# The layer norms of a graph block applied on GpSimd, gelu folded into an eviction, and the side steps placed anew

## What was changed

The bn_aggr of the norms and their apply tiles leave VectorE (but for the first lng): GpSimd works out mean and variance from the bn_stats halves, takes the power, and applies scale, gain and shift. Each norm has buffers of its own. The w1 evictions apply gelu, and the separate gelu pass is gone. The tables that place the steps, the list of steps on bank 6, and the split of evictions between ScalarE and VectorE are new. FINAL_AT is as before.

```diff
-AUX1_LAST = {0: ([], ["pw0", "ln1_stats0"]), 1: (["ln1_stats1"], ["pw1"]), 2: (["ot0"], ["norm", "ln1_relu0"]),
+AUX1_LAST = {0: ([], ["pw0", "ln1_stats0"]), 1: (["ln1_stats1", "ln1_norm"], ["pw1"]), 2: (["ot0"], ["norm", "ln1_relu0"]),
...
 BESIDE = {
-    4: ([], ["h1t0"]), 5: ([], ["h1t1"]), 6: ([], ["g0", "g1", "rt0"]), 7: (["rt1"], []), 8: (["wo0"], []),
-    9: (["wo1"], []), 10: ([], ["ag0a", "ag0b", "ag0c"]), 11: (["ag0"], []), 13: ([], ["ag1a", "ag1b"]),
-    14: ([], ["ag1c", "x2t0"]), 15: (["ag1"], []), 16: (["x2t1"], ["w10"]), 17: ([], ["w11"]), 18: (["w12"], ["w13"]),
-    21: (["w20"], ["w21"]), 22: (["x1t0"], []), 23: (["x1t1", "q0"], []), 24: ([], ["v0"]), 25: (["q1"], ["v1"]),
-    26: (["k0", "k1"], []),
+    5: (["h1t0"], []), 6: (["h1t1", "rt0"], ["g0", "g1"]), 7: (["rt1"], []), 8: (["wo0"], ["wo1"]),
+    10: ([], ["ag0a", "ag0b", "ag0c", "ag0"]), 13: ([], ["ag1a"]), 14: (["x2t0"], []),
+    15: (["ag1b", "ag1c"], ["ag1"]), 16: ([], ["x2t1"]), 18: (["w10", "w11", "w12", "w13"], []), 19: ([], ["w20"]),
+    21: ([], ["w21"]), 22: (["x1t0"], ["x1t1"]), 23: (["q0"], []), 24: (["k0"], ["v0"]), 25: ([], ["v1", "q1"]),
+    26: (["k1"], []),
 }
 ASIDE = {
-    0: ([], ["ln1_stats0"]), 1: ([], ["ln1_stats1", "x1b"]), 3: (["ln1_relu0"], ["ln1_relu1"]),
-    5: ([], ["h1t0", "rden"]), 6: (["h1t1"], ["g0", "rt0", "g1"]), 7: (["rt1", "gsplit"], []), 8: (["wo0"], []),
-    9: (["gmid"], []), 10: (["wo1", "ln2_stats0"], ["ln2_stats1"]), 11: (["ln2_apply0", "ag0", "ln2_apply1"], []),
-    14: ([], ["lng_stats0"]), 15: (["x2t0"], ["ag1"]), 16: (["x2t1"], ["lng_stats1", "w10"]),
-    17: ([], ["w11", "lng_apply0"]), 18: (["lng_apply1"], ["w12"]), 19: (["w13"], ["gelu"]),
-    20: (["lng_relu"], ["keep"]), 21: (["w20"], ["w21"]), 22: (["x1t0"], []), 23: (["x1t1", "q0"], ["ln3_stats0"]),
-    24: (["ln3_stats1"], ["v0"]), 25: (["q1", "v1"], ["qstack"]), 26: (["k0", "k1"], ["kstack"]),
-    27: ([], ["ln3_apply0", "ln3_apply1"]),
+    1: ([], ["ln1_stats0", "x1b", "ln1_stats1", "ln1_norm"]), 3: ([], ["rden"]), 4: (["ln1_relu0", "ln1_relu1"], []),
+    5: ([], ["h1t0"]), 6: ([], ["h1t1", "g0", "rt0", "g1"]), 7: (["gsplit"], ["rt1"]), 8: (["wo0"], []),
+    9: (["gmid"], ["wo1", "ln2_stats0"]), 10: ([], ["ln2_stats1"]), 11: (["ln2_norm", "ag0"], []),
+    15: (["lng_stats0"], ["ag1", "lng_norm0"]), 16: (["x2t0"], []), 17: ([], ["x2t1", "lng_stats1"]),
+    18: (["w10", "w11", "w12", "w13"], []), 19: ([], ["w20"]), 20: (["lng_norm1", "lng_relu"], []),
+    21: (["keep"], ["w21"]), 22: (["x1t0"], ["x1t1", "ln3_stats0"]), 23: ([], ["ln3_stats1"]),
+    24: (["k0"], ["q0", "v0"]), 25: ([], ["v1", "q1"]), 26: (["k1", "ln3_norm"], ["qstack"]), 29: ([], ["kstack"]),
 }
 BESIDE_LAST = {
     4: (["rt0"], ["rt1"]), 6: ([], ["wo0"]), 7: (["wo1"], []),
-    13: (["x2t0"], ["x2t1"]), 14: ([], ["w10", "w11"]), 15: (["w12"], ["w13"]), 17: (["w20"], ["w21"]),
+    13: (["x2t0"], ["x2t1"]), 14: ([], ["w10", "w11", "w12", "w13"]), 17: (["w20"], ["w21"]),
 }
 ASIDE_LAST = {
     2: ([], ["x1b"]), 3: (["rden"], []), 4: (["rt0"], ["rt1"]), 6: ([], ["wo0"]), 7: (["wo1"], []),
-    9: (["ln2_stats0"], ["ln2_stats1"]), 11: (["ln2_apply0"], ["ln2_apply1"]), 13: (["x2t0"], ["x2t1"]),
-    14: ([], ["w10", "w11"]), 15: (["w12"], ["w13"]), 16: (["gelu"], []), 17: (["w20"], ["w21"]), 18: ([], ["ln3_stats0"]),
-    19: ([], ["ln3_stats1"]), 21: (["ln3_apply0"], []), 22: (["ln3_apply1"], []),
+    9: (["ln2_stats0"], ["ln2_stats1"]), 10: (["ln2_norm"], []), 13: (["x2t0"], ["x2t1"]),
+    14: ([], ["w10", "w11", "w12", "w13"]), 17: (["w20"], ["w21"]), 18: ([], ["ln3_stats0"]),
+    19: ([], ["ln3_stats1"]), 20: (["ln3_norm"], []),
 }
-ON_O = ('ag1', 'g1', 'h1t1', 'k1', 'v0', 'v1', 'w21', 'wo0', 'x1t1')
+ON_O = ('ag1', 'g1', 'h1t1', 'k0', 'v0', 'v1', 'w10', 'w12', 'wo1', 'x1t0', 'x1t1')
 AV_AT = (10, 12)
-LO_BY_SCALAR = (7, 9, 10, 11, 13, 14, 19, 22, 23, 25, 26, 28, 29, 30, 31)
-HI_BY_VECTOR = (3, 12, 17, 23, 28, 29)
-PAIRED = (0, 6, 7, 10, 13)
+LO_BY_SCALAR = (4, 5, 6, 7, 9, 10, 11, 13, 14, 16, 17, 18, 20, 22, 25, 28, 29, 30, 31)
+HI_BY_VECTOR = (1, 10, 12, 15, 17, 23, 24, 29)
+PAIRED = (0, 2, 4, 10, 12, 13)
...
-        def scale(c, n, k):
-
-            L = ln[c]
-            i = n * 2 + k
-            hold(L["mv_done"], i + 1)
-            if c == "next" and k == 1:
-
-                hold(h1_done, n * 2 + 2)
+        def scale_first(L):
+
+            hold(L["mv_done"], 1)
             nc.gpsimd.tensor_scalar(L["ve"][:, :], L["mv"][:, :, 1], 1.0, EPS, ALU.mult, ALU.add).then_inc(L["ve_done"], 1)
             nc.gpsimd.tensor_scalar(L["nm"][:, :], L["mv"][:, :, 0], -1.0, 0.0, ALU.mult, ALU.add).then_inc(L["ve_done"], 1)
-            hold(L["ve_done"], i * 2 + 2)
-            nc.gpsimd.tensor_tensor(L["rstd"][:, :], L["ve"][:, :], neg_half[:, :], ALU.pow).then_inc(L["rstd_done"], 1)
+            hold(L["ve_done"], 2)
+            nc.gpsimd.tensor_tensor(L["rstd"][:, :], L["ve"][:, :], neg_half[:, :], ALU.pow).then_inc(L["rstd_done"], 2)
+
+        def moments(c, i, tiles, stats_at):
+
+            L = ln[c]
+            S = L["stats"]
+            total, apart, spread, nm, ve = (L[k][:, tiles] for k in ("total", "apart", "spread", "nm", "ve"))
+            hold(L["stats_done"], stats_at)
+            nc.gpsimd.tensor_tensor(total, S[:, tiles, 1], S[:, tiles, 4], ALU.add)
+            nc.gpsimd.tensor_tensor(apart, S[:, tiles, 1], S[:, tiles, 4], ALU.subtract)
+            nc.gpsimd.tensor_tensor(spread, S[:, tiles, 2], S[:, tiles, 5], ALU.add).then_inc(L["step"], 1)
+            hold(L["step"], i * 4 + 1)
+            nc.gpsimd.tensor_scalar(nm, total, -0.5, 0.0, ALU.mult, ALU.add)
+            nc.gpsimd.tensor_scalar(spread, spread, 1.0 / D, EPS, ALU.mult, ALU.add)
+            nc.gpsimd.tensor_tensor(apart, apart, apart, ALU.mult).then_inc(L["step"], 1)
+            hold(L["step"], i * 4 + 2)
+            nc.gpsimd.tensor_scalar(apart, apart, 0.25, 0.0, ALU.mult, ALU.add).then_inc(L["step"], 1)
+            hold(L["step"], i * 4 + 3)
+            nc.gpsimd.tensor_tensor(ve, spread, apart, ALU.add).then_inc(L["step"], 1)
+            hold(L["step"], i * 4 + 4)
+
+        def rescale(c, i, k, rows_, tiles, gain):
+
+            L = ln[c]
+            nc.gpsimd.tensor_tensor(L["rstd"][:, tiles], L["ve"][:, tiles], neg_half[:, tiles], ALU.pow).then_inc(L["rstd_done"], 1)
+            hold(L["rstd_done"], i + 1)
+            for t in range(tiles.start, tiles.stop):
+                ins = nc.gpsimd.tensor_scalar(rows_[:, t, :], rows_[:, t, :], L["nm"][:, t:t + 1], L["rstd"][:, t:t + 1],
+                                              ALU.add, ALU.mult)
+            ins.then_inc(L["scaled"], 1)
+            hold(L["scaled"], k + 1)
+            part = rows_[:, tiles, :]
+            nc.gpsimd.tensor_tensor(part, part, rows_b(gain, tiles.stop - tiles.start), ALU.mult).then_inc(L["gained"], 1)
+            hold(L["gained"], k + 1)
 
         def pool_step(s, n, par):
-            if isinstance(n, int) and n == 0 and s == "lng_apply1":
-                return
-            if s == "ln1_stats1":
-                scale("next", n, 0)
-                L = ln["next"]
-                hold(L["rstd_done"], n * 2 + 1)
+            if n == 0 and s == "lng_stats1":
+                scale_first(ln["lng"])
+            if s == "ln1_norm":
+                L = ln["ln1"]
+                moments("ln1", n, slice(0, T), n + 1)
+                nc.gpsimd.tensor_tensor(L["rstd"][:, :], L["ve"][:, :], neg_half[:, :], ALU.pow).then_inc(L["rstd_done"], 1)
+                hold(L["rstd_done"], n + 1)
                 nc.gpsimd.tensor_tensor(L["nmr"][:, :], L["nm"][:, :], L["rstd"][:, :], ALU.mult).then_inc(nmr_done, 1)
             if s == "gsplit":
 
@@ -287,13 +316,13 @@
                 nc.gpsimd.tensor_tensor(parts[:, 2, :], rem, parts[:, 1, :], ALU.subtract).then_inc(glo_done, 1)
 
                 nc.gpsimd.tensor_tensor(gf, gf, rows_b("bc"), ALU.subtract).then_inc(gb_done, 1)
-            if s == "lng_stats1":
-                scale("next", n, 1)
-            if s == "lng_apply1":
-                hold(lng_applied, n * 1 + 1)
-                nc.gpsimd.tensor_tensor(gf, gf, rows_b("g1"), ALU.mult).then_inc(lng_affine, 1)
-                hold(lng_affine, n * 2 + 1)
...
+            if s in ("lng_norm0", "lng_norm1"):
+                half = int(s[-1])
+                tiles = slice(HT * half, HT * (half + 1))
+                i = (n - 1) * 2 + half
+                moments("lng", i, tiles, 2 * n + half + 1)
+                rescale("lng", i + 2, i, gf, tiles, "g1")
...
-        def statistics(c, n, k, src, half):
-
-            L = ln[c]
-            i = n * 2 + k
+        def statistics(c, src, half):
+
             for t in range(HT * half, HT * (half + 1)):
-                ins = nc.vector.bn_stats(L["stats"][:, t, :], src[:, t, :])
-            if half == 0:
-                return
-            if c == "next" and k == 1:
-
-                hold_dve(L["rstd_done"], i)
```

(102 more changed lines are left out.)

7 lines of the change are left out of this document (1 added, 6 removed).

## The computation

```python
h = relu(layernorm(x))                          # ln1
g = L_norm @ h @ Wc + bc                        # convolution over the graph
x1 = relu(layernorm(g) * g1 + be1) + h          # lng
o = masked_attention(x1 @ Wq, x1 @ Wk, x1 @ Wv) # 4 heads of 32
x2 = layernorm(x1 + o @ Wo + bo) * g2 + be2     # ln2
m = gelu(x2 @ W1 + b1) @ W2 + b2                # hidden width 256
y = x + layernorm(x2 + m) * g3 + be3            # ln3
```

## Baseline

| what | before |
|---|---|
| median of 3 runs | 1251.21 us |
| profiled execution, its own time | 1250.95 us |
| its span | 1247.8 us |
| TensorE matmul busy | 1138.8 us (91%) |
| VectorE busy | 901.4 us (72%) |
| ScalarE busy | 794.7 us (64%) |
| GpSimd busy | 407.0 us (33%) |
| chain that ended last, by engine | PE 46%, DVE 12%, issue 3%, ACT 3%, POOL 2% |

### Profiler output for the unedited kernel

One profiled execution on the slowest core, in us unless ns is written; L12 is line 12 of the kernel. 1 busy time (PEld: TensorE's weight loads), 2 busy tenths in 40 slices (PEclk: granted clock), 3 DMA queues, 4 the chain that ended last, 5 costly groups with the idle time before them and its releaser, 6 DMA issues.

```text
span 1247.8 us, 25629 instructions
## 1 busy us (share of the span) xinstructions
PE 1138.8 (91%) x10166; PEld 754.4 (60%) x10166; DVE 901.4 (72%) x2129; ACT 794.7 (64%) x1427; POOL 407.0 (33%) x412
## 2 busy tenths in 40 slices
PE   5699999999997698999999999999999999998875
PEld 3465665556664375576576676667667657655544
DVE  4876777677765357778777787787777877868575
ACT  3455554555441467858867867885886885876652
POOL 3433433334340022142443244233424334341101
PEclk9799999999999799999999999999999999999888
DMA  7001011101100200201200300400210120120000
GB/s 211 8 11 34 1 35 34 35 2 35 34 18 6 71 2 22 56 2 35 77 2 19 93 2 2 110 2 2 77 35 2 53 58 3 35 63 15 18 18 18
DMA packets 64214, 42.27 MB, mean 34 GB/s; under 512 B 2272, under 2 KB 61024, under 8 KB 64096
## 3 DMA queue, kind: packets, MB, share of 16 engines
q1 hardware_dynamic: 64096, 40.64, 11.8%
HBM read 21.76 MB, written 12.58 MB: 28 GB/s over the span
## 4 chain that ended last, share of the span: by engine, by line
PE 46%; DVE 12%; issue 3%; ACT 3%; POOL 2%; DMA 0%; SPq 0%; DVEq 0%; ACTq 0%; POOLq 0%
PE banks L1948 13%; PE banks L1937 9%; PE banks L1964 6%; PE banks L416 6%; DVE prob L1748 6%; PE banks L1921 2%; PE banks L444 2%; PE banks L408 2%; POOL rstd_next L271 2%; PE banks L401 1%; DVE stats_next L338 1%; DVE work L354 1%; ACT h1x L308 1%; PE banks L1905 1%; DVE pt L1757 1%
## 5 line engine op out<-in xcount | busy, mean ns | idle before, releaser
L1748 DVE CUSTOM_DVE_ANT_0 prob<-banks,off 128x1024 f32<-128x1024 f32 x256 | 307.6, 1217 | 132.2 <-PE banks L1937 131.2
L1584 ACT ACTIVATE prob<-prob,ntop 128x1024 f32<-128x1024 f32 x256 | 294.0, 1148 | 44.7 <-DVE ntop L1748 44.7
L1948 PEld LDWEIGHTS banks<-ident,prob 128*128 128x128 f32 x2048 | 228.2, 143 | 144.6 <-issue 99.1
L1948 PE MATMUL banks<-ident,prob 128*128 128x128 f32 x2048 | 279.7, 280 | 26.3 <-DVE pt L1757 16.5
L1937 PE MATMUL banks<-qk 32*128 32x512 f32 x512 | 148.1, 655 | 15.4 <-DVE ntop L1748 8.5
L1605 ACT ACTIVATE pt<-banks 128x512 f32<-128x512 f32 x208 | 123.8, 595 | 48.9 <-PE banks L1948 48.9
L1937 PE MATMUL banks<-kswap,qswap 32*128 32x512 f32 x512 | 148.1, 655 | 0.0
L1111 PE MATMUL banks<-hT 128*128 128x512 f32 x256 | 126.2, 617 | 5.2 <-ACT prob L804 3.7
L804 ACT ACTIVATE prob<-banks,nmax 128x1024 f32<-128x1024 f32 x64 | 71.2, 1112 | 89.1 <-DVE nmax L925 88.9
L1134 PE MATMUL banks<-pt,hrow 128*128 128x512 f32 x256 | 119.9, 593 | 0.7 <-DVE pt L934 0.7
L1964 PE MATMUL banks<-pt,vrow 128*32 128x256 f32 x1984 | 119.9, 382 | 0.0
(11 more groups left out here) (191 smaller groups left out, 1758.6 us busy)
## 6 DMA issues: line engine op xcount, KB each, us to landing
xin<-in_x SPq DMA_DIRECT2D x8, 512.0 KB, 5.1
pt<-in_adj SPq DMA_DIRECT2D x8, 512.0 KB, 10.3
after_block<-xn SPq DMA_DIRECT2D x8, 512.0 KB, 3.5
h1x<-after_block SPq DMA_DIRECT2D x8, 512.0 KB, 4.5
x_of_two_batches<-h1x SPq DMA_DIRECT2D x8, 512.0 KB, 3.2
qswap<-qk SPq DMA_DIRECT2D x16, 256.0 KB, 3.4
hid<-x_of_two_batches SPq DMA_DIRECT2D x7, 512.0 KB, 5.2
hid<-after_block SPq DMA_DIRECT2D x7, 512.0 KB, 4.0
```

Source lines behind the costliest of these rows:

```text
L1584: nc.scalar.activation(prob[:, u % SLOTS, :], prob[:, u % SLOTS, :], ACT.Exp, bias=ntop[:, u:u + 1], scale=-1.0, accum_out=den[:, par, u:u ...
L1748: nc.vector.tensor_tensor_reduce(prob[:, u % SLOTS, :], scores[u % 2], off[:, u // H, :], 1.0, 3.0e38, ALU.add, ALU.min, ntop[:, u:u + 1]) ...
L1948: ins = nc.tensor.transpose(banks[:, BANK_T + half, P * q:P * (q + 1)], prob[:, u % SLOTS, P * t:P * (t + 1)], ident[:, :])
```

## On the chip

The kernel now needs 0.59% less time.

The changed kernel takes 1243.12 us (median of 4 runs, 1242.21 to 1245.2), beside 1250.53 us for the kernel before: a ratio of 0.9941, 95% interval 0.9926 to 0.9956, so 7.4 us faster. The profiled execution took 1245.2 us with a span of 1243.4 us.

What follows compares the result with a forecast made beforehand. The prediction took TensorE to set the pace in block 2's steady batches. Its terms, -6 + 7 - 3 + 2 + 5 = +5 us, gave 1256 us, shaded to 1255, range 1241 to 1267.

Steps and rivals of the forecast that it cites:

- TensorE sets the pace: Steady batches of block 2: TensorE busy 76.55 of 80 us, so freed time returns at most 3.4 us per 80, about 24 us.
- A quarter to a third of that gap comes back: Block 2: apply tiles off VectorE and the gelu pass off ScalarE return that share of TensorE's gap, -6 us.
- all four w1 products in one step: Block 2: third product waits for a 1.28 us table load and first gelu, less one product; some 1 us in seven batches, +7.
- The last batch loses 4 us: Last batch: -3 us for the gelu pass, +2 for the ln2 chain, +5 for ln3_norm ahead of rd0's broadcast.
- -3 for the gelu pass: Last batch: TensorE's wait of 3.12 us for the separate gelu pass shrinks, -3 us.
- +2 for ln2 on GpSimd: Last batch: ln2's moments, power, tiles and two passes of 2.37 us run on GpSimd alone, +2 us.
- +5 for ln3_norm ahead of the rd0 broadcast: Last batch, unit 20: the norm keeps GpSimd some 6 us longer before the broadcast TensorE waits for, +5 us.
- The other side: Strongest opposing case: early table load, half of TensorE's gap closed (-11 us), last-batch +5 partly hidden, 1243 us; chance of faster 0.34.
- the early table load: Part of the opposing case, at the w1 products: ScalarE loads gelu's table ahead of the product; no size of its own.

## Afterwards

### Why the prediction was wrong

The main cause of the outcome, 1243.12 us against 1250.53 us: the steady batches of block 2 (the six between the first, batch 0, and the last) fell from 99.08 to 97.84 us each and batch 0 from 92.45 to 89.53, because TensorE's waits there shrank (those of over 0.3 us from 3.23 to 2.21 us a steady batch, and from 11.0 to 7.6 us in batch 0); that is 10.4 us, of which the last batch gives 4.6 us back; the rest of the 7.4 us between the medians no trace shows. No part of the change did it alone: with the new placement alone a steady batch took 100.8 us, with the norms on GpSimd alone 99.2, with the gelu fold alone 99.8; norms and placement gave 98.7, and with the fold 97.8. The waits say how the parts lean on each other. The placement clears waits of 0.85, 0.94 and 0.40 us, but alone it makes one of 1.84 us behind the gelu pass, one of 1.45 us behind the ln3 tiles on VectorE and one of 0.42 us; with the norms on GpSimd the last two go, and the fold turns the 1.84 into 0.95 us. The other two pairs, the fold with the placement and the fold with the norms, were not tried.

- *TensorE sets the pace, so freed time on VectorE and ScalarE can return at most its gap.* Right. In every variant the period is 95.5 to 96.0 us plus the waits of over 0.3 us on TensorE (3.23 before, 2.21 after, 3.1 with the gelu pass back, 4.97 with placement alone), but for the one with dummy work on VectorE (106.5 us, in the batch shown 106.3 with 8.61 us of waits), where TensorE's clock fell too (granted 0.97). The gap itself was read too large: 3.4 us in the 80 us looked at, but only 3.5 in the 99.1 us of a whole batch, so 20 us over the same 560 us and not 24.
- *A quarter to a third of that gap comes back, -6 us; against it all four w1 products in one step cost TensorE 1 us in each of seven batches, +7 us.* This is the step that failed: the two together were to leave +1 us, and ahead of the last batch -10.4 was measured. The wait itself is there, 0.95 us in each of the six steady batches. But what comes back was booked far too small. The three waits that went come to 2.2 us a steady batch, 13 us over six, and batch 0 gave 2.9 more. The share had been taken from an average, with no look at what ended each wait; two of the three, 0.85 us at a bank that two steps shared and 0.40 us at masked scores, are gone with the new placement alone and stay with the norms alone, so their return needed no freed time on VectorE. The new order of steps had no term of its own in the sum.
- *The w1 wait is charged in full, as a loss that folding gelu brings.* That was the other side of the same mistake, for the wait stands in the place of a longer one. With the separate pass put back behind the w1 evictions, and all else as in the change, the wait of 0.95 us vanished, one of 1.84 us appeared on the evictions behind the pass, and the batch took 98.69 us instead of 97.84: in this order of steps the fold gains 0.85 us a steady batch, 5.1 us over six. In the old order of steps, but for the w1 steps set together, it lost 0.7 us a batch (99.8 against 99.1). The norms and the placement without the fold gave the other 5.3 us; that this is close to the 6 us forecast is luck, since each of them alone lost time, and the forecast had counted ScalarE's freed time in.
- *The last batch loses 4 us: -3 for the gelu pass, +2 for ln2 on GpSimd, +5 for ln3_norm ahead of the rd0 broadcast.* Right in kind, and in sum (+4.6) by luck: +5 and +2 were waits that grew by 8.5 and 4.0, and waits elsewhere in that stretch shrank by as much as hid it. The wait ahead of rd0 went from 2.42 to 10.94 us, that ahead of x2t0, which is ln2's, from 0.64 to 4.67; putting the pass back cost 5.2 us there. With ln3_norm moved one unit later, behind the broadcast, the wait was 0.81 us and the kernel took 1236.95 us, so the change as made left about 6 us there.
- *The other side: the freed engines close half of the gap, and the kernel ends at 1243 us.* The number was met, 1243.12 us, by another way: the steady batches closed 7.4 of their 20.9 us of idle time, a third, and batch 0 gave the rest. Nor did the early table load come that was named with it: the load still stands ahead of the first gelu, and the wait is there.

### What to carry to other kernels

Where one engine sets the pace, list its waits of a period one by one with what ends each, and ask of each whether the change moves that. Price a new wait only against the one that it replaces: here, in the new order of steps, a wait of 0.95 us at a folded gelu replaced one of 1.84 us behind a separate pass. And test the parts of such a change in pairs too, for here three parts, each of which alone made a steady batch longer, made it 1.2 us shorter together. When work moves to an engine that was idle, look through that engine's program order for small steps that others wait for, above all in the last iteration: one broadcast of 0.61 us queued behind a norm of 14 us cost 8.5 us of waiting, and moving one table entry gave back 6.

### What the runs showed of the hardware

An apply tile of VectorE that began under a pass of GpSimd lasted till the pass ended. In the kernel before, timeline of a steady batch:

```profile
868.03 2.37 POOL L1504 TENSOR_TENSOR post<-post,v_b 128x1024 f32<-128x1024 f32 x1
868.10 3.15 DVE L354 TENSOR_SCALAR work<-work,nm_next,rstd_next 128x128 f32<-128x128 f32 x4 [0.61 <-POOL rstd_next L271]
...
872.32 1.11 DVE L354 TENSOR_SCALAR work<-work,nm_next,rstd_next 128x128 f32<-128x128 f32 x4
```

Four tiles that begin under a GpSimd pass of 2.37 us take 3.15 us, and four with GpSimd idle take 1.11 us (277 ns each). Taken one by one in the trace, the first of the four under the pass takes 2.39 us and ends as the pass does, and the other three take 0.34 us each, as they do with GpSimd idle. The Trainium skill, page "SBUF — State Buffer", section "SBUF: two separate sides", says that VectorE and GpSimd share a port pair under an exclusive lock: of a GpSimd operation and a VectorE operation that uses two ports or has two inputs in SBUF, the one that starts first holds the pair for its whole instruction and the other waits. This trace agrees as far as the waiting goes, the excess of 2.04 us being most of the pass's 2.37 us; whether these tiles ran in such a mode no view shows. So part of what the move saves on VectorE was waiting and not arithmetic: the 48 tiles of the convolution norm in the window from 560 to 1120 us cost 25.5 us, 531 ns each, nearly twice the 277 ns of undisturbed ones.

A table load took 1283 ns in every trace, and gelu in the eviction cost no more than the plain bias (686 ns for 128x512, against 680 ns in the kernel before and 687 ns in the changed kernel with the pass put back). The Trainium skill, page "ScalarE activation tables: per-element evaluation and per-set limits", section "What a function is on this engine", says that a switch between functions of different sets costs one load of 1283 ns and that the function itself doesn't change the price of the instruction; the traces agree with both.

Unexpected was that 10.5 us less work on VectorE per batch, with the order of steps kept, made the period no shorter (99.25 us against 99.08).
